# Rows of maxima sent from ScalarE's queue, weights scaled out of one array of queries, and clears, loads and buffers moved

**Profile.** How to read it: one execution, slowest core, us unless ns; L and a number is a source line. 1 busy time by engine, 2 the same in 40 slices (tenths; PEclk the granted TensorE clock), 3 DMA queues, 4 the chain that set the end, 5 groups by cost and what they waited for, 6 DMA issues and landing times.

```text
span 242.9 us, 5536 instructions
## 1 busy us (share of the span) xinstructions
PE 181.7 (75%) x2077; PEld 122.0 (50%) x2082; DVE 167.2 (69%) x332; ACT 158.7 (65%) x265; POOL 149.1 (61%) x139
## 2 busy tenths in 40 slices
PE   0509699989347799499991996981988769759984
PEld 0108245544226677367661765660756535536663
DVE  3996298988967878267890585665786635778542
ACT  6435859794137588458992597594498968735860
POOL 8653039899836688458893566598289780754100
PEclk9986979999755579858998597696797979968999
DMA  7999905389999479995899699736040000011113
GB/s 146 330 393 294 217 20 166 104 164 182 257 191 144 126 188 231 189 169 140 203 192 241 190 188 179 139 93 134 0 96 5 1 3 0 0 43 46 63 66 130
DMA packets 33773, 34.41 MB, mean 142 GB/s; under 512 B 6460, under 2 KB 30164, under 8 KB 33620
## 3 DMA queue, kind: packets, MB, share of 16 engines
q1 hardware_dynamic: 33424, 33.85, 61.1%
q10 hardware_dynamic: 324, 0.22, 0.4%
HBM read 21.08 MB, written 8.39 MB: 121 GB/s over the span
## 4 chain that ended last, share of the span: by engine, by line
PE 29%; DVE 17%; ACT 14%; SPq 11%; POOL 11%; DMA 9%; issue 7%; ACTq 0%; POOLq 0%; DVEq 0%
DMA qk<-q_scr 6%; POOL rot_or_w L474 5%; PE ps L1266 5%; PE ps L1220 5%; PE ps L1349 4%; PE ps L1337 4%; SPq L327 3%; PE ps L1243 3%; ACT ctx_or_p L666 3%; DVE prod_or_out L884 3%; PE ps L1164 3%; POOL prod_or_out L512 3%; SPq L340 2%; DVE hl_or_h L899 2%; DMA qk<-mrow 2%
## 5 line engine op out<-in xcount | busy, mean ns | idle before, releaser
L914 DVE TENSOR_REDUCE nmax<-ps 128x8 f32<-128x512 f32 x64 | 42.7, 687 | 22.4 <-PE ps L1164 21.5
L666 ACT ACTIVATE ctx_or_p<-ps 128x512 f32<-128x512 f32 x64 | 37.4, 585 | 31.5 <-PE ps L1220 31.5
L512 POOL TENSOR_TENSOR proj_or_probs<-ctx_or_p,proj_or_probs 128x512 f16<-128x512 f32 x32 | 37.1, 1170 | 32.0 <-ACT proj_or_probs L679 31.9
L1220 PE MATMUL ps<-qk,k_st 97*64 97x192 f16 (+2 forms) x416 | 31.3, 274 | 16.1 <-DMA qk<-q_scr 11.7
L512 POOL TENSOR_TENSOR prod_or_out<-ctx_or_p,prod_or_out 128x512 f16<-128x512 f32 x32 | 37.2, 1171 | 8.5 <-ACT prod_or_out L679 8.2
L1164 PE MATMUL ps<-qk,q_st 96*64 96x192 f16 (+2 forms) x416 | 31.7, 276 | 10.6 <-DVE nmax L914 10.6
L474 POOL TENSOR_TENSOR rot_or_w<-prod_or_out 128x512 f32<-128x512 f32 x16 | 23.0, 1456 | 13.3 <-DVE prod_or_out L884 12.9
L1164 PEld LDWEIGHTS ps<-qk,q_st 96*64 96x64 f16 x416 | 20.1, 134 | 18.9 <-DVE nmax L914 9.9
L1220 PEld LDWEIGHTS ps<-qk,k_st 97*64 97x64 f16 x416 | 18.0, 128 | 22.5 <-DMA qk<-q_scr 12.7
L726 ACT ACTIVATE trig_or_ffn<-ps,b1u,sc 128x512 bf16<-128x512 f32 x32 | 23.3, 778 | 7.8 <-PE ps L1337 7.7
L1266 PE MATMUL ps<-wo,o_buf 128*128 128x256 f32 x64 | 23.3, 498 | 2.0 <-ACT o_buf L687 2.0
(11 more groups left out here) (120 smaller groups left out, 349.5 us busy)
## 6 DMA issues: line engine op xcount, KB each, us to landing
k_scr<-hl_or_h SPq DMA_DIRECT2D x12, 256.0 KB, 2.9
k_st<-k_scr SPq DMA_DIRECT2D x16, 176.0 KB, 3.8
qk<-q_scr SPq DMA_DIRECT2D x32, 88.0 KB, 4.1
xln_or_v<-v_all SPq DMA_DIRECT2D x16, 144.0 KB, 3.5
qk<-in_w SPq DMA_DIRECT2D x4, 512.0 KB, 10.2
trig_or_ffn<-in_w SPq DMA_DIRECT2D x8, 256.0 KB, 6.3
out_y<-prod_or_out SPq DMA_DIRECT2D x8, 256.0 KB, 2.1
x_sb<-in_x SPq DMA_DIRECT2D x1, 1536.0 KB, 9.3
```

Source lines behind the costliest of these rows:

```text
L512: nc.gpsimd.tensor_tensor(p_lo[ph % 2][:, cols], p32[:, g, :], p_hi[ph % 2][:, cols], ALU.subtract).then_inc(plo_ok, 1)
L666: nc.scalar.activation(p32[:, g, :], ps[:, 2 + g % 2, :], ACT.Exp, scale=SM_SCALE).then_inc(exp_ok, 1)
L914: V.tensor_reduce(nmax[:, ph % 2, HG * g:HG * g + HG], ps[:, g % 2, :].rearrange("p (h k) -> p h k", k=SEQ), AX.X, ALU.max, negate=True).t ...
L1220: ins = T.matmul(ps[64 * s:64 * s + 64, 2 + g % 2, cols], k_st[b][0:KROWS + 1, tr, c:c + SEQ], qk[0:KROWS + 1, b, 0, heads, c:c + SEQ], st ...
```

**Timings so far.**

| what | before |
| --- | --- |
| median of three runs | 242.83 us |
| profiled execution, its own time | 244.84 us |
| its span in the profile | 242.9 us |
| busy: PE, DVE, ACT, POOL | 181.7, 167.2, 158.7, 149.1 us |
| DMA share, 60 to 92, 92 to 124, 124 to 156 us | 0.89, 0.90, 1.00 |
| DMA share, 156 to 200 us | 0.21 |
| rate of the DMA engines, 124 to 156 us | 197 GB/s |
| loads of the weights in the loop | 8 of 256 KB, median 6.3 us to landing |
| a row of maxima: loads, median to landing | 16 of 8 KB, 4.1 us |

**Task.**

```python
x = x + xattn(layernorm(x), ctx_1024, pos, pos, Wq, Wkv, Wout, bout)
x = x + ffn(layernorm(x), W1, b1, W2, b2, s_act1, s_act2)
# xattn: q, k rotated; w = softmax(q k^T / sqrt(8)); (w v) Wout + bout
# ffn: fq(t, s, lo, hi) = clip(round(t / s), lo, hi) * s, scale of a weight = max|W| / 7
#      h = fq(x, s1, -8, 7) @ fq(W1)^T + b1;  out = fq(relu(h), s2, 0, 15) @ fq(W2)^T + b2
```

**Patch.**

- The row of maxima is sent by a DMA from ScalarE's own queue right behind the copy that makes it; SyncE's queue only waits for that copy, to keep its order. Both copies of a chunk's queries are loaded together, one to two steps earlier for the second copy.
- The weights are loaded once, into `qk[:, 1, 0]` (before: `qk[:, 1, 1]`), and scaled from there in four operations of 128x1024 before the loop; the eight reloads and the eight scalings of 128x512 inside the loop are gone. `qk[:, 1, 0]` is cleared by ScalarE after that, and `qk[:, 1, 1]` by one DMA; before, it was ScalarE in the first stage and five DMAs.
- GpSimd's memsets of `v_all` and of the pads of the second buffers stand later: the former wait for two casts of VectorE.
- The variances of the second normalisation come in three parts (tiles 0 to 7, 8 to 11, 12 to 15; before, two of eight), and the quantised input has two buffers.
- The constant row of the feed-forward part uses another PSUM bank, and scales, biases and rounding of the weights run some steps earlier.

Cut to its core:

```diff
-    raw = qk[:, 1, 1, :, :].rearrange("p h t -> p (h t)").bitcast(f32).rearrange("p (i h n) -> p i h n", i=2, h=2)
+    raw = qk[:, 1, 0, :, :].rearrange("p h t -> p (h t)").bitcast(f32).rearrange("p (i h n) -> p i h n", i=2, h=2)
     hq = [b.bitcast(bf16).rearrange("p (f t) -> p f t", f=FT) for b in (w1f, w2f)]
-    xq = hl_or_h[:, 0:2 * WT * DIM].bitcast(f32).rearrange("p (n d) -> p n d", n=WT)
-    xq16 = hl_or_h[:, 2048:3072].bitcast(bf16).rearrange("p (n d) -> p n d", n=WT)
+    spare = qk[:, 0, 1, :, :].rearrange("p h t -> p (h t)")
+    xq = [b[:, 0:2 * WT * DIM].bitcast(f32).rearrange("p (n d) -> p n d", n=WT) for b in (hl_or_h, spare)]
+    xq16 = [b[:, 2048:3072].bitcast(bf16).rearrange("p (n d) -> p n d", n=WT) for b in (hl_or_h, spare)]
...
-    ZEROED = 16 * 8
+    ZEROED = 16 * 5
     TABLE_BANKS = (0, 1, 2, 3)
-    PARTS2 = ((0, TILES // 2), (TILES // 2, TILES))
+    PARTS2 = ((0, 2 * WT), (2 * WT, 3 * WT), (3 * WT, TILES))
...
-            zero_around(1)
+            sp.dma_start(qk[0:KROWS, 1, 1, :, :].rearrange("r h t -> r (h t)"),
+                         qk[0:KROWS, 0, 1, :, :].rearrange("r h t -> r (h t)")).then_inc(ld_zero, 16)
...
-            def load_main_q(chunk, b, copy):
+            def load_main_q(chunk, b):
                 for row, heads, cols in shares():
-                    r = row + 2 * HD * copy
-                    sp.dma_start(qk[r:r + 2 * HD, b, 0, heads, :].rearrange("r h t -> r (h t)"),
-                                 chunk_of(0, chunk)[:, cols]).then_inc(ld_main[b], 16)
...
-            def max_row(it, j):
-
+            def after_row(it, j):
                 sp.wait_ge(m_sb, 4 * it + j + 1)
-                sp.dma_start(max_row_of(j), mrow[:, j % 2, :]).then_inc(m_row[j % 2], 16)
-
-            def load_weights(i, q):
-
-                source = t[("w1", "w2")[i]].rearrange("(k p) n -> p k n", p=P)
-                raw = (w1f, w2f)[i][:, q * WIDE:(q + 1) * WIDE]
-                if i:
-                    sp.dma_start(raw.rearrange("p (k n) -> p k n", k=2), source[:, 2 * q:2 * q + 2, :]).then_inc(ld_w[i][q], 16)
-                else:
-                    sp.dma_start(raw, source[:, q // 2, q % 2 * WIDE:(q % 2 + 1) * WIDE]).then_inc(ld_w[i][q], 16)
...
             def loads(it):
 
                 chunk, p = 2 * it, 4 * it
                 if it:
-                    max_row(it, 0)
-                    load_main_q(chunk, 0, 1)
+                    after_row(it, 0)
                     load_v(p, 0)
                     if it < TAIL - 1:
                         sp.wait_ge(keys_ok[it + 1], KEY_STORES)
                         sp.wait_ge(s_ps, GROUPS * (p + 2))
                         load_max_k(chunk + 2, 0)
-                    extras(p)
-                    max_row(it, 1)
+                    after_row(it, 1)
                     if it < TAIL - 1:
                         sp.wait_ge(queries_ok[it + 1], QUERY_STORES)
                         load_max_q(chunk + 2, 0)
                     load_main_k(chunk + 1, 1)
-                    load_main_q(chunk + 1, 1, 0)
+                    load_main_q(chunk + 1, 1)
                     extras(p + 1)
-                max_row(it, 2)
-                if it:
-                    load_main_q(chunk + 1, 1, 1)
+                after_row(it, 2)
                 load_v(p + 2, 1)
                 if it < TAIL - 1:
                     sp.wait_ge(s_ps, GROUPS * (p + 4))
                     load_max_k(chunk + 3, 1)
                 extras(p + 2)
-                max_row(it, 3)
+                after_row(it, 3)
                 if it < TAIL - 1:
                     load_max_q(chunk + 3, 1)
                     load_main_k(chunk + 2, 0)
-                    load_main_q(chunk + 2, 0, 0)
+                    load_main_q(chunk + 2, 0)
...
-            max_row(0, 0)
-            for copy in range(2):
-                load_main_q(1, 1, copy)
+            after_row(0, 0)
             sp.wait_ge(keys_ok[1], KEY_STORES)
             sp.wait_ge(queries_ok[1], QUERY_STORES)
             sp.wait_ge(s_ps, 2 * GROUPS)
             load_max_k(2, 0)
             load_max_q(2, 0)
-            max_row(0, 1)
-            sp.wait_ge(prod_half, 4 * NWIDE)
+            after_row(0, 1)
+            sp.wait_ge(zeros_ok, 4)
+            load_main_q(1, 1)
             extras(1)
...
-            pads(1)
-            pool.memset(xln_or_v[:, WT * DIM:], 0.0).then_inc(v_clear, 1)
             pool.wait_ge(consts_ok, 2)
             rstd1(0, 0, WT)
+            pool.wait_ge(consts_ok, 4)
+            pool.memset(xln_or_v[:, WT * DIM:], 0.0).then_inc(v_clear, 1)
             for i in range(2):
                 pool.memset(v_all[:, :, i, :, HD], 1.0 - i).then_inc(v_ones, 1)
+            pads(1)
...
-                if j == 1:
+                if j == 0:
                     rstd2(0)
             low_part(TAIL - 1, 2)
             add_bias(TAIL - 1, 2)
             add_bias(TAIL - 1, 3)
+            rstd2(1)
             low_part(TAIL - 1, 3)
             pool.wait_ge(r2_ok, 1)
             add_constant(0)
-            rstd2(1)
-            for n in range(1, NWIDE):
+            add_constant(1)
+            rstd2(2)
+            for n in range(2, NWIDE):
...
-            def clear_maxima(b, i):
-
-                part = qk[:, b, 1, i * HEADS // 2:(i + 1) * HEADS // 2, :].rearrange("p h t -> p (h t)").bitcast(f32)
+            def clear(b, a, i):
+
+                part = qk[:, b, a, i * HEADS // 2:(i + 1) * HEADS // 2, :].rearrange("p h t -> p (h t)").bitcast(f32)
                 nc.scalar.activation(part, zero[:, 0:1].to_broadcast([P, HEADS * CHUNK // 4]), ACT.Copy
                                      ).then_inc(zeros_ok, 1)
 
             for i in range(2):
-                clear_maxima(0, i)
+                clear(0, 1, i)
...
+                act.wait_ge(m_sb, p + 1)
+                act.dma_start(max_row_of(ph), mrow[:, ph % 2, :]).then_inc(m_row[ph % 2], 16)
+
+            def weight_scaled(i, half):
+
+                cols = slice(half * 2 * WIDE, (half + 1) * 2 * WIDE)
+                nc.scalar.activation((w1f, w2f)[i][:, cols], raw[:, i, half, :], ACT.Identity, scale=ISW[:, i:i + 1],
+                                     bias=rnd[:, 0:1]).then_inc(ws_ok[i], 1)
...
+                    act.wait_ge(isw_ok, 1)
+                    act.wait_ge(rows_ok, 2)
+                    act.wait_ge(prod_half, 4 * NWIDE - 4)
+                    weight_scaled(0, 0)
+                    weight_scaled(1, 0)
+                    act.wait_ge(prod_half, 4 * NWIDE)
+                    weight_scaled(0, 1)
                     max_copy(0, 0)
-                if n < 2:
-                    act.wait_ge(wm_ok[n], 1)
-                    clear_maxima(1, n)
                 high_part(n, 0)
                 if n + 1 < NWIDE:
                     v_high(n + 1)
                 if n + 2 < NWIDE:
                     norm1(n + 2)
-
-            def weight_scaled(i, q):
-
-                act.wait_ge(ld_w[i][q], 16)
-                if i == 0 and q == 0:
-                    act.wait_ge(isw_ok, 1)
-                    act.wait_ge(rows_ok, 2)
-                part = (w1f, w2f)[i][:, q * WIDE:(q + 1) * WIDE]
-                nc.scalar.activation(part, part, ACT.Identity, scale=ISW[:, i:i + 1], bias=rnd[:, 0:1]).then_inc(ws_ok[i], 1)
+            weight_scaled(1, 1)
+            for i in range(2):
+                act.wait_ge(ws_ok[i], 2)
+                clear(1, 0, i)
...
-                if 6 <= s < 14:
-                    weight_scaled((s - 6) // 4, (s - 6) % 4)
...
+                    scales()
...
+            variance(3, *PARTS2[1], TILES + PARTS2[1][1], var2_ok)
             normalise(last, 2)
             residual(last, 1)
             moments(last, 1)
@@ -1080,22 +1064,19 @@
             clip_hidden(0, (0,))
             normalise(last, 3)
             clip_hidden(0, (2, 4))
+            norm2_factors(1)
+            norm2(2)
+            clip_hidden(0, (6,))
             residual(last, 3)
             moments(last, 3)
-            clip_hidden(0, (6,))
-            variance(3, *PARTS2[1], 2 * TILES, var2_ok)
-            for n in range(NWIDE):
-                if n == 0:
-                    clip_hidden(1, (0,))
-                    norm2_factors(1)
-                    norm2(2)
-                    clip_hidden(1, (2,))
-                    finish(0, 0)
-                    clip_hidden(1, (4, 6))
-                    finish(0, 1)
-                    continue
-                if n + 2 < NWIDE:
-                    norm2(n + 2)
+            variance(4, *PARTS2[2], 2 * TILES, var2_ok)
+            clip_hidden(1, (0, 2))
+            finish(0, 0)
+            norm2_factors(2)
+            clip_hidden(1, (4, 6))
+            finish(0, 1)
+            norm2(3)
+            for n in range(1, NWIDE):
```

(70 more changed lines are left out.)

**Forecast.** The prediction took the chain that ends last as the bound, its loop still partly crowded by loads. Gains 4 + 7 - 2 + 2 = 11 us from 242.8 us gave about 232 us, 226.5 to 238.5 us in 8 of 10 cases.

**Effect.** Run time went down by 10.5%.

The kernel takes 218.04 us (median of four runs, 217.07 to 218.67) against 243.35 us before (242.69 to 244.23): a ratio of 0.8955 with a 95% interval of 0.8905 to 0.9004, so 25.3 us less. Executions that took over 1.5% longer than the fastest of their kernel stay in the medians and are left out of the ratios. The profiled execution's own time is 218.67 us, its span 216.7 us.

The account below looks back on a forecast made before the run.

Parts of the forecast that it names:

- First stage, 4 us forecast: First stage: VectorE's cast of the trig parts no longer runs beside GpSimd's memset of v_all; about 4.4 us go, 4.0 counted.
- Loop, 7 us forecast: Loop: TensorE's waits of 11.7 us for queries and 2.5 us for a row of maxima; half of 14.2 us gained, 7.
- Other loads still crowd the engines: Loop: other loads still crowd the engines after eight 256 KB reloads go, so only half of 14.2 us counted.
- Entry to the loop, -2 us: Between first maxima and first exponentials: ScalarE gets two clears and one scaling, about 5 us; some 3 fit idle time, 2 lost.
- Issues against scalings, 0: Loop, ScalarE: sixteen DMA issues roughly replace its eight scalings, counted as 0.
- Feed-forward, 2 us: Feed-forward: TensorE's 3.55 us wait for the third chunk's normalisation, behind a GpSimd power; variances now come earlier, 2 us gained.
- The delay that it feared ahead of the first output matmuls: Feed-forward: the normalisation stands ahead of a clip the first output matmuls need, so only 2 us of 3.55 counted.

**Why the prediction was wrong.**

The direction was right; 11 us were forecast and 25.3 us came. The main cause of the measured outcome is that the loop's work is issued in a better order. With only the rows of maxima on ScalarE's queue, both query loads together, the stores to scratch one step earlier and the power for the second normalisation one step earlier, the kernel took 229.07 us (median of four, 224.49 to 232.21), 15.6 us less than before. Its loop, from first to last row of maxima, was then 97.5 us in the trace of an execution of 224.49 us, against 116.6 us before and 100.1 us with the full change. The first stage and the feed-forward stage kept their length in it: the first row came at 65.9 us (before 66.4, full change 60.6), and from the last row to the end it was 59.3 us (60.0 and 56.0). So their gains belong to the other edits, none of which was run alone.

- **First stage, 4 us forecast: right in mechanism, 5.8 us by the traces.** The cast beside GpSimd's memset fell from 4.68 to 0.23 us. The estimate left out that the pads of the second buffers had held up VectorE as well: four operations on positions took 1.1 to 1.3 us beside such a memset before, and 0.18 us each after, with those memsets moved behind them. The Trainium skill, "SBUF — State Buffer", section "SBUF: two separate sides", states that the port pair shared by VectorE and GpSimd is "an exclusive lock, not a bandwidth split"; the trace agrees in so far as the cast ended 0.09 us after the two memsets beside it; which of them began first can't be told from records 0.01 us apart.
- **Loop, 7 us forecast: the step that failed.** The prediction took half of 14.2 us of TensorE's waits for queries and for one row of maxima as the gain, and left the other half to loads that still crowd the DMA engines. From the first exponential to the last row 18.4 us went. Three things were missed. First, a wait is more than its length: behind a wait of 3.36 us TensorE ran at 1.2 GHz for over 9 us, and that step took 6.4 us more than the one before it. With the wait filled by matmuls whose result nobody reads, the granted clock stayed at 1.00 and the same step was 3.0 us shorter. Second, one of the long steps (12.9 us) was no matter of loads: VectorE stood behind GpSimd's power, and the power moved alone took 2.5% off the kernel, about 6.0 us (235.9 against 242.7 us by medians). The prediction looked at a power only in the feed-forward stage, and the 6.4 us that TensorE waited for VectorE's maxima in the loop were left out of its sum. Third, the late issues hide one another: the rows on ScalarE's queue and the earlier query loads, which are all that its loop term rests on, alone took only 0.7% off, about 1.7 us (240.11 against 242.7 us by medians). In that trace TensorE then stood 5.7 us for queries whose loads came behind late stores, and 5.1 us for maxima behind the late power.
- **"Other loads still crowd the engines": not the limit.** Taking out the eight reloads of 256 KB changed nothing in the time that could be told from zero (238.52 us with the old order, interval of the ratio 0.9732 to 1.0052; 230.3 us against 229.07 us with the new order). With the old order two long steps did shorten without the reloads, from 12.2 and 12.8 to 6.5 and 8.2 us, but others grew. The DMA share of 0.9 to 1.0 was no measure of what a shorter list of loads would bring.
- **Entry to the loop, -2 us: right in size, in part by luck.** From the first row to the first exponential the traces give -2.0 us. ScalarE puts one scaling and two clears (1.23 us, and 3.69 us for both) ahead of the second row. But the one wait of 2.5 us for a row of maxima, which the prediction counted in the loop, lay in this stretch. With the new order alone, without scaling and clears there, the stretch took 6.15 us, against 7.09 us before and 9.11 us after, so scaling and clears cost up to 3.0 us. What the row's own queue gave back isn't shown: with the power alone moved earlier, which leaves the row on SyncE's queue, the stretch took 6.23 us.
- **Issues against scalings, 0: about right.** An ordinary step was 5.8 us in the kernel before, with a scaling and no issue on ScalarE, and 5.8 us in the changed kernel, with an issue and no scaling. With both in it, when the order alone was changed, it was 6.5 us, and ScalarE was busy 5.7 us of that beside an issue of 0.5 us. So moving the scalings out of the loop pays for the issues; this was read from traces and not run by itself.
- **Feed-forward, 2 us: right in mechanism, 4.0 us by the traces.** TensorE's wait of 3.55 us for the third chunk went. So did the stretch of 5.5 us at 1.2 GHz behind it, which the estimate didn't count. The delay that it feared ahead of the first output matmuls is there: TensorE's waits for clips grew from 1.5 to 2.8 us.

**What to carry to other kernels.**

Look for periodic long steps before adding up waits: compare each step's length with that of its undisturbed neighbours, and take the whole difference as what the late issue may cost, not its wait alone. In these traces the waits of 2.3, 3.36, 3.55 and 5.7 us that TensorE's clock was read behind were followed by at least 4.7 us at a granted clock of 0.50. Late issues in different in-order programs (a load behind a wait, a store just ahead of its load, a power behind another tile's work) hid one another here, so try such moves together before judging any one by its run alone. A nearly full DMA share (0.9 to 1.0 here) isn't yet a limit: see whether the transfers were late or long.

**What was not expected of the hardware.**

With matmuls that nobody reads put into three waits of TensorE, it did more work and the kernel still didn't get slower (ratio 0.9869, 0.9763 to 0.9974). In the other direction, one wait of 2.3 us for queries that is left in the changed kernel was followed by 7.6 us at a granted clock of 0.50 with TensorE busy throughout, and that step took 10.8 us:

```profile
131.90:139.50 7.60, 7.60 (x88) 5.40 (x89) 4.67 (x11) 4.08 (x7) 3.46 (x3) 0.50 0.97 169
```

The step before it took 5.8 us: a wait shorter than half of a step, with the slow stretch behind it, made that step nearly twice as long.
